# Two graph-attention layers on eight cores: bias and b loaded on SyncE's queue, joint roots, y negated on ScalarE, new order of work

**Trace summary.** The page is one execution under the profiler, slowest core; times in us unless marked ns, Lnnn a source line. Parts: engine busy times, 40 slices in busy tenths (PEclk is TensorE's granted clock), DMA queues, the critical chain, the costliest instruction groups (busy, mean ns, idle before and its releaser), DMA issues.

```text
span 117.6 us, 3222 instructions; the slowest of 8 cores (116.9 to 117.6 us)
## 1 busy us (share of the span) xinstructions
PE 102.9 (87%) x1018; PEld 85.1 (72%) x1018; DVE 103.0 (88%) x271; ACT 86.2 (73%) x212; POOL 58.1 (49%) x67
## 2 busy tenths in 40 slices
PE   0085999999999799999977978999999999999970
PEld 0054355849597699999977956899997958779970
DVE  0459999999799989879999868999999899999952
ACT  1544999999979999999999988969696544444000
POOL 5072684892191079999019492999980050000000
PEclk9999999999999999999999999999999999999998
DMA  3599999999999999999930774058995023000002
GB/s 56 97 249 309 289 241 264 248 284 204 331 346 342 235 305 293 257 223 143 113 42 0 109 89 30 0 45 56 79 66 36 3 6 45 0 0 6 0 0 89
DMA packets 13540, 16.26 MB, mean 138 GB/s; under 512 B 4947, under 2 KB 11476, under 8 KB 12500
## 3 DMA queue, kind: packets, MB, share of 16 engines
q1 hardware_dynamic: 6704, 12.78, 37.8%
q0 software_dynamic: 6528, 3.15, 28.4%
q10 hardware_dynamic: 292, 0.13, 0.4%
HBM read 18.94 MB, written 0.26 MB: 163 GB/s over the span
## 4 chain that ended last, share of the span: by engine, by line
PE 58%; DMA 14%; SPq 10%; issue 5%; DVE 5%; ACT 5%; DVEq 0%; ACTq 0%
DMA adj<-adjT 14%; PE O L494 9%; PE S L466 8%; PE O L499 8%; PE S L467 8%; PE S L468 8%; PE O L503 8%; PE O L501 8%; SPq L335 4%; SPq L341 2%; SPq L338 2%; DVE rows L739 2%; SPq L347 1%; PE T L425 1%; ACT wts L626 1%
## 5 line engine op out<-in xcount | busy, mean ns | idle before, releaser
L626 ACT ACTIVATE wts<-S,key_scale 128x256 f32<-128x256 f32 (+1 forms) x96 | 44.9, 569 | 12.4 <-PE S L468 7.7
L1059 POOL TENSOR_TENSOR roots<-moments,neg_half 128x4 f32<-128x4 f32 (+1 forms) x17 | 18.2, 1081 | 20.9 <-DVE squares_x L768 13.5
L867 DVE TENSOR_TENSOR wts<-adj,wts 128x1024 f32<-128x1024 f32 x22 | 26.5, 1221 | 2.3 <-ACT wts L633 1.4
L466 PE MATMUL S<-q_T,keys 128*128 128x256 f16 (+1 forms) x92 | 28.0, 305 | 0.5 <-ACT wts L626 0.5
L468 PE MATMUL S<-q_T,keys 128*128 128x256 f16 (+1 forms) x92 | 28.0, 305 | 0.0
L467 PE MATMUL S<-q_T,keys 128*128 128x256 f16 (+1 forms) x92 | 28.0, 305 | 0.0
L503 PE MATMUL O<-vals,wts_lo 128*128 128x129 f16 x160 | 27.9, 219 | 0.0
L499 PE MATMUL O<-vals,wts 128*128 128x129 f16 x160 | 27.9, 221 | 0.0
L501 PE MATMUL O<-vals,wts 128*128 128x128 f16 x160 | 27.8, 218 | 0.0
L1059 POOL TENSOR_TENSOR key_scale<-y_ss,neg_half 128x4 f32<-128x4 f32 x8 | 19.8, 2656 | 11.7 <-DVE y_ss L823 11.7
L873 DVE TENSOR_TENSOR wts_lo<-wts 128x1024 f16<-128x1024 f32 x20 | 23.9, 1220 | 0.3
(11 more groups left out here) (91 smaller groups left out, 131.3 us busy)
## 6 DMA issues: line engine op xcount, KB each, us to landing
adj<-adjT SPq DMA_DIRECT2D x8, 1024.0 KB, 16.4
y_rows<-y_keys SPq DMA_DIRECT2D x8, 256.0 KB, 9.1
keys<-yT POOLq DMA_DIRECT2D x16, 128.0 KB, 9.0
rows<-x_keys SPq DMA_DIRECT2D x7, 256.0 KB, 7.5
vals<-y_keys POOLq DMA_DIRECT2D x8, 128.0 KB, 8.5
out<-x_res SPq DMA_DIRECT2D x1, 192.0 KB, 2.0
x_res<-x_own SPq DMA_DIRECT2D x1, 128.0 KB, 3.6
x_res<-x_own SPq DMA_DIRECT2D x1, 64.0 KB, 2.1
```

What stands on the lines that cost most here:

```text
L466: nc.tensor.matmul(o, k[:, 0, :], q[:, 0, :], start=True, stop=False)
L626: last = nc.scalar.activation(e[:, c], S[i % 2][:, c], ACT.Exp if layer else ACT.Tanh, scale=key_scale[layer][:, t0 + j:t0 + j + 1])
L867: nc.vector.tensor_tensor(tiles(wts[i % SLOTS]), a, tiles(e), ALU.mult).then_inc(wts_ready, 1)
L1059: nc.gpsimd.tensor_tensor(out_, in_, neg_half[:, 0:in_.shape[1]], ALU.pow).then_inc(ready, 1)
```

**Timings so far.**

| | before |
|---|---|
| time, median of 3 runs | 119.96 us (119.55 to 120.42) |
| the profiled execution: its own time | 119.16 us |
| its span on the slowest core | 117.6 us |
| TensorE busy | 102.9 us, 87% |
| VectorE busy | 103.0 us, 88% |
| ScalarE busy | 86.2 us, 73% |
| GpSimd busy | 58.1 us, 49% |
| DMA | 16.26 MB, mean 138 GB/s |

**Reference program.**

```python
def layer0(x, A_shape, W, bias, b):
    y = norm(x, axis=-1, keepdims=True)
    A = x @ x.T / (y @ y.T)
    A = exp(tanh(A * b / 8.0) * 8.0) * A_shape
    A = A / sum(A, axis=-1, keepdims=True)
    return (A @ x) @ W.T + bias

def layer1(x, y, adj):
    cos = l2norm(x) @ l2norm(y).T
    P = softmax(cos + (1.0 - adj) * -1e10, axis=-1)
    return 0.5 * (P @ y) + 0.5 * x

h = maximum(layernorm(x), 0.0)          # x, y: 4096 x 128, adj: 4096 x 4096
x = x + layer0(h, adj, W, bias, b)
h = maximum(layernorm(x), 0.0)
x = x + layer1(h, y, adj)
```

**Patch.**

- b and bias were loaded on ScalarE's queue at its start. They are now loaded on SyncE's queue, behind group 1 of x, and TensorE spreads them before its first turn of keys.
- For groups 1 to 4 of x, one instruction of GpSimd takes both roots (128x8 in place of two of 128x4). It waits for variance and length; who needed the layernorm's root of such a group now waits for both.
- The eight negations of y rows move from VectorE to ScalarE, with a semaphore for each group.
- Every engine has a new order. Two casts of y (`split_y`) and one negation come at ScalarE's start, the second y group's squares stay there, and the loads are issued in another order.

```diff
 TENSOR_AT = dict(
-    turn_keys=[0, 4, 6, 9, 10, 21, 25, 26],
-    spread_rows=[1],
+    turn_keys=[1, 4, 7, 8, 11, 22, 25, 27],
+    spread_rows=[0],
     turn_q0=[2, 3],
     turn_att=[40, 46],
     project=[41, 47],
-    turn_q1=[45, 52],
+    turn_q1=[45, 53],
...
 SCALAR_AT = dict(
...
-    copy_keys=[2, 8, 11, 15, 16, 34, 38, 41],
+    copy_keys=[7, 10, 15, 19, 22, 35, 39, 42],
     square_own=[0, None],
     make_q0=[1, None],
-    copy_q0=[3, 5],
-    split_q0=[4, 6],
+    copy_q0=[4, 6],
+    split_q0=[3, 11],
...
-    split_y=[28, 29, 31, 55, 59, 61, 62, 66],
-    square_y=[7, 9, 32, 57, 58, 60, 67, 76],
-    copy_att=[54, 63],
-    copy_att_T=[56, 65],
-    split_q1=[64, 71],
+    split_y=[5, 8, 57, 59, 63, 75, 78, 79],
+    negate_y=[9, 55, 61, 69, 76, 85, 87, 88],
+    square_y=[2, 12, 28, 34, 60, 62, 64, 68],
+    copy_att=[56, 65],
+    copy_att_T=[58, 67],
+    split_q1=[66, 74],
...
 VECTOR_AT = dict(
-    mask=[27, 40, 41, 42, 47, 52, 55, 63, 68, 74, 75, 78, 80, 82, 83, 86, 116, 119, 122, 123, 124, 127, 131,
-        132, 133, 135, 137, 139, 143, 145, 146, 149],
+    mask=[28, 35, 39, 42, 46, 53, 61, 62, 70, 72, 73, 74, 76, 78, 79, 82, 110, 113, 117, 118, 121, 122, 125,
+        126, 129, 130, 131, 134, 137, 138, 141, 142],
...
-    square_x=[None, 8, 26, 28, 48, 60, 61, 62],
+    square_x=[None, 17, 22, 31, 38, 55, 59, 66],
...
-    negate_yT=[58, 59, 70, 76, 77, 95, 96, 101],
+    negate_yT=[51, 67, 80, 87, 94, 95, 98, 101],
-    negate_y=[69, 71, 72, 98, 99, 102, 104, 114],
-    sum_1=[87, 107],
+    negate_y=[None, None, None, None, None, None, None, None],
+    sum_1=[83, 97],
...
 POOL_AT = dict(
-    rstd_x=[4, 5, 6, 7, 12, 13, 14, 15],
+    rstd_x=[2, None, None, None, None, 7, 8, 11],
     inv_own=[0, 1],
-    inv_x=[None, 3, 8, 10, 16, 21, 23, 24],
-    cast_yT=[2, 9, 11, 17, 18, 19, 20, 22],
-    add_yT=[25, 26, 31, 34, 35, 42, 46, 52],
-    add_y=[27, 28, 29, 37, 44, 45, 48, 49],
-    inv_y=[30, 32, 33, 38, 39, 47, 50, 51],
+    inv_x=[None, 3, 4, 5, 13, 18, 19, 21],
+    cast_yT=[6, 9, 10, 12, 14, 15, 16, 17],
+    add_yT=[22, 26, 28, 31, 36, 42, 43, 46],
+    add_y=[24, 29, 38, 39, 44, 45, 47, 48],
+    inv_y=[20, 23, 25, 27, 32, 34, 40, 41],
...
 DMA_AT = dict(
-    load_x=[None, 0, 1, 4, 5, 7, 8, 10],
-    load_adj=[6, 12, 13, 15, 16, 17, 19, 20],
-    load_w=[9],
-    load_y=[2, 3, 11, 14, 18, 21, 22, 23],
+    load_x=[None, 0, 4, 5, 6, 8, 10, 12],
+    load_adj=[9, 11, 15, 16, 17, 20, 21, 22],
+    load_rows=[1],
+    load_w=[14],
+    load_y=[2, 3, 7, 13, 18, 19, 23, 24],
...
+        both = lambda g: g > 0 and centred(g)
+        rstd_done = lambda g: (x_inv, g) if both(g) else (x_rstd, count(lambda k: not both(k), g))
...
+            def load_rows():
+                sp.dma_start(row_in[:, D:D + 1], b.rearrange("(a d) -> a d", a=1)).then_inc(const_in, 16)
+                sp.dma_start(row_in[:, 0:D], bias.rearrange("(a d) -> a d", a=1)).then_inc(const_in, 16)
...
+            def negate_y(g):
+                act.wait_ge(y_hi, g + 1)
+                nc.scalar.activation(vals[1][:, 1, group(g), 0:D], vals[1][:, 0, group(g), 0:D], ACT.Copy,
+                                     scale=-1.0).then_inc(y_negated[g], 1)
...
             act.dma_start(x_res[:, 1, :], x_own[1]).then_inc(own_in[0], 16)
-            act.dma_start(row_in[:, D:D + 1], b.rearrange("(a d) -> a d", a=1)).then_inc(const_in, 16)
-            act.dma_start(row_in[:, 0:D], bias.rearrange("(a d) -> a d", a=1)).then_inc(const_in, 16)
...
             def add_y(g):
-                pool.wait_ge(y_negated, count(rows_by_dma, g))
+                pool.wait_ge(y_negated[g], 1)
...
             def inv_x(g):
-                pool.wait_ge(x_ss[g], 1)
-                inverse_root(roots[:, g, 1, :], moments[:, g, 1, :], x_inv)
+                if both(g):
+                    pool.wait_ge(x_var, g + 1)
+                    pool.wait_ge(x_ss[g], 1)
+                    inverse_root(roots[:, g, :, :], moments[:, g, :, :], x_inv)
+                else:
+                    pool.wait_ge(x_ss[g], 1)
+                    inverse_root(roots[:, g, 1, :], moments[:, g, 1, :], x_inv)
```

More of the change, by code:

```diff
@@ L43 @@
 TENSOR_AT = dict(
-    scores=[5, 7, 8, 11, 12, 14, 15, 18, 19, 23, 28, 29, 31, 33, 34, 36, 48, 49, 50, 51, 54, 55, 57, 58, 60, 62,
-        63, 66, 67, 70, 72, 73],
-    turn_keys=[0, 4, 6, 9, 10, 21, 25, 26],
-    spread_rows=[1],
+    scores=[5, 6, 9, 10, 12, 14, 15, 17, 21, 23, 26, 28, 31, 32, 34, 36, 48, 49, 50, 51, 54, 56, 57, 59, 60, 62,
+        63, 67, 69, 70, 73, 74],
+    turn_keys=[1, 4, 7, 8, 11, 22, 25, 27],
+    spread_rows=[0],
     turn_q0=[2, 3],
@@ L50 @@
     project=[41, 47],
-    turn_q1=[45, 52],
-    products=[13, 16, 17, 20, 22, 24, 27, 30, 32, 35, 37, 38, 39, 42, 43, 44, 53, 56, 59, 61, 64, 65, 68, 69,
-        71, 74, 75, 76, 77, 78, 79, 80],
+    turn_q1=[45, 53],
+    products=[13, 16, 18, 19, 20, 24, 29, 30, 33, 35, 37, 38, 39, 42, 43, 44, 52, 55, 58, 61, 64, 65, 66, 68,
+        71, 72, 75, 76, 77, 78, 79, 80],
     keep_warm=[None, None, None, None],
@@ L57 @@
 SCALAR_AT = dict(
-    weights=[10, 13, 14, 17, 19, 23, 24, 27, 35, 36, 42, 43, 45, 48, 49, 52, 68, 69, 70, 72, 73, 74, 75, 77, 78,
-        79, 80, 81, 82, 83, 84, 85],
-    exps=[12, 18, 20, 21, 22, 25, 26, 37, 39, 40, 44, 46, 47, 50, 51, 53, None, None, None, None, None, None,
+    weights=[13, 14, 17, 20, 21, 24, 29, 30, 37, 38, 43, 44, 47, 48, 50, 53, 70, 71, 72, 73, 77, 80, 81, 82, 83,
+        84, 86, 89, 90, 91, 92, 93],
+    exps=[16, 18, 23, 25, 26, 27, 31, 32, 40, 41, 45, 46, 49, 51, 52, 54, None, None, None, None, None, None,
@@ L61 @@
         None, None, None, None, None, None, None, None, None, None],
     rectify_x=[None, None, None, None, None, None, None, None],
-    split_x=[None, None, None, None, None, None, 30, 33],
+    split_x=[None, None, None, None, None, None, 33, 36],
     square_x=[None, None, None, None, None, None, None, None],
-    copy_keys=[2, 8, 11, 15, 16, 34, 38, 41],
+    copy_keys=[7, 10, 15, 19, 22, 35, 39, 42],
     square_own=[0, None],
     make_q0=[1, None],
-    copy_q0=[3, 5],
-    split_q0=[4, 6],
+    copy_q0=[4, 6],
@@ L70 @@
+    split_q0=[3, 11],
     split_yT=[None, None, None, None, None, None, None, None],
     negate_yT=[None, None, None, None, None, None, None, None],
-    split_y=[28, 29, 31, 55, 59, 61, 62, 66],
-    square_y=[7, 9, 32, 57, 58, 60, 67, 76],
-    copy_att=[54, 63],
-    copy_att_T=[56, 65],
-    split_q1=[64, 71],
-    store=[None, 86],
+    split_y=[5, 8, 57, 59, 63, 75, 78, 79],
+    negate_y=[9, 55, 61, 69, 76, 85, 87, 88],
+    square_y=[2, 12, 28, 34, 60, 62, 64, 68],
+    copy_att=[56, 65],
@@ L78 @@
+    copy_att_T=[58, 67],
+    split_q1=[66, 74],
+    store=[None, 94],
 )
 VECTOR_AT = dict(
-    mask=[27, 40, 41, 42, 47, 52, 55, 63, 68, 74, 75, 78, 80, 82, 83, 86, 116, 119, 122, 123, 124, 127, 131,
-        132, 133, 135, 137, 139, 143, 145, 146, 149],
-    low=[None, None, None, None, None, None, None, None, None, None, None, 79, 81, None, 84, 88, 118, 121, 125,
-        126, 128, 129, 134, 138, 140, 141, 142, 144, 147, 148, 150, 151],
+    mask=[28, 35, 39, 42, 46, 53, 61, 62, 70, 72, 73, 74, 76, 78, 79, 82, 110, 113, 117, 118, 121, 122, 125,
+        126, 129, 130, 131, 134, 137, 138, 141, 142],
@@ L85 @@
+    low=[None, None, None, None, None, None, None, None, None, None, None, 75, 77, None, 81, 84, 112, 115, 119,
+        120, 123, 124, 127, 128, 132, 133, 135, 136, 139, 140, 143, 144],
     stats_own=[0, 2],
-    stats_x=[None, 5, 10, 15, 21, 32, 33, 38],
-    var_x=[12, 13, 19, 20, 34, 36, 37, 44],
+    stats_x=[None, 5, 11, 12, 21, 29, 34, 37],
+    var_x=[6, 7, 15, 24, 32, 36, 40, 41],
     shift_x=[None, None, None, None, None, None, None, None],
     centre_own=[1, 3],
-    centre_x=[None, 6, 14, 23, 24, None, None, None],
@@ L91 @@
-    norm_x=[None, None, None, None, None, 49, 50, 51],
+    centre_x=[None, 9, 14, 18, 25, None, None, None],
+    norm_x=[None, None, None, None, None, 47, 48, 49],
     square_own=[None, 4],
-    square_x=[None, 8, 26, 28, 48, 60, 61, 62],
[L94 to L100, removed]
+    square_x=[None, 17, 22, 31, 38, 55, 59, 66],
@@ L101 @@
+    ones_x=[13, 27, 45, 50, 63, None, None, None],
+    low_keys=[None, 19, 26, 33, 43, 57, None, None],
+    low_x=[None, None, None, None, None, None, 56, 58],
+    scale_x=[16, 23, 30, 44, 54, 60, 65, 71],
+    take_rows=[10],
+    make_q0=[None, 8],
+    low_q0=[20],
     square_y=[None, None, None, None, None, None, None, None],
-    max_y=[46, 66, 85, 97, 103, 105, 111, 136],
+    max_y=[52, 64, 68, 69, 89, 99, 106, 108],
     low_yT=[None, None, None, None, None, None, None, None],
-    negate_yT=[58, 59, 70, 76, 77, 95, 96, 101],
+    negate_yT=[51, 67, 80, 87, 94, 95, 98, 101],
@@ L105 @@
     low_y=[None, None, None, None, None, None, None, None],
-    negate_y=[69, 71, 72, 98, 99, 102, 104, 114],
-    sum_1=[87, 107],
[L108 to L118, removed]
```

(57 more changed lines are left out.)

**After the run.** The kernel now needs 1.3% more time.

| | before | after |
|---|---|---|
| time, median of 4 runs each | 119.75 us (118.97 to 120.42) | 120.95 us (120.58 to 121.81) |
| after against before | | 1.0131, 95% interval 1.0086 to 1.0176 |
| the profiled execution: its own time, and its span on the slowest core | 119.16 us, 117.6 us | 121.81 us, 120.3 us |
| spans of the eight cores | 116.9 to 117.6 us | 117.4 to 120.3 us |

What follows compares the result with a forecast made beforehand. The prediction took loads and a VectorE, ScalarE and TensorE relay to bound the head, and almost all TensorE from about 41 us, except the passage between layers. +1.0 - 1.0 - 0.7 = -0.7 us took 119.96 to 119.3 us, range 117.4 to 121.3 us.

Steps and rivals of the forecast that it cites:

- Bias behind x delays the first turn to 8.8 us, and first scores by 1.0 us: Head: bias and b behind x group 1 push the first key turn from 6.4 to 8.8 us; first scores 1.0 us later.
- Two y casts and one negation go into ScalarE's early idle time: ScalarE's start: two casts of 0.62 us each, one on the chain at 35.55 us, and one negation fill idle time.
- This gives about 1.0 us back in the middle: The gain claimed for moving y casts and a negation into ScalarE's early idle time: about 1.0 us.
- adj lands where it did; SyncE no longer stands before adj 6 and 7: The adj transfer awaited until 29.84 us lands about as before; SyncE's hold until 33.96 us goes; nothing counted.
- VectorE loses eight negations, which shortens the passage by 0.7 us: Passage between the layers: VectorE loses negations of 0.34 us; four or five there may shorten it by 0.7 us.
- Joint roots save 0.4 us each, off the path: GpSimd: a joint root saves perhaps 0.4 us against two of 1.13 us, off the path.
- The rival that was named: ScalarE doesn't recover 1.0 us at the head; negations add 0.5 us in the passage: 121.4 us; slower by over 1%: 0.23.

**Why the prediction was wrong.**

**The measured outcome and its main cause.** The kernel became 1.3% slower (ratio 1.0131, interval 1.0086 to 1.0176), 120.95 us against 119.75 us, where 0.6% faster was forecast. The cause is a head that brings the first mask 2.0 us later (20.7 us against 18.6 us, mean of the cores); from there the end follows by a fixed 93.9 to 94.2 us on every core, so no later slack takes it up. In the mean of the profiled cores the loss is 1.4 us: 2.0 us up to the first mask, 1.0 us won from there to the end of layer 0, and 0.4 us lost behind it. Split at the first weights instead, it is 1.2 us lost, 0.2 us won and 0.4 us lost. The forecast had 1.0 us lost, 1.0 us won and 0.7 us won. Of the 2.0 us, 1.2 us are there at the first weights (0.9 us at the first scores): TensorE's queue waits for bias, and ScalarE's queue squares y group 0 before it copies the query. The two are nearly level. Bias came last on four cores, y on three, and on one they came level; on seven of the eight the two were less than 0.7 us apart. With either taken away alone the kernel was still 1.2% slower than the kernel before. On the core where y landed latest, ScalarE stood until 10.6 us, and that core alone set the profiled execution's time (120.3 us, against a median of 118.1 us). Putting only these squares in front of the query in the kernel before cost 1.9%, with y landing later than in the changed kernel; giving it the whole new head, with y loaded earlier, cost 0.9%. Taking both the squares and the wait for bias out of the changed kernel's way left it 0.7% over the kernel before (interval 0.3 to 1.0%), where it had been 1.3% on another chip, and 1.2% on the same chip with the squares alone taken away. So the head is the main cause by these runs, and accounts for about half of the loss. Of the other half, 0.4 us lie in a stretch that no change of the head touched, from the end of layer 0 on.

**"Bias behind x delays the first turn to 8.8 us, and first scores by 1.0 us".** Right in kind and, for the scores, in size: TensorE waited for bias until 6.6 to 8.05 us, the turn came at 8.7 us on the core that the forecast had read and at 7.9 us in the mean, and first scores were 0.9 us later in the mean. What was wrong is that the sum stopped there. It took the first scores for the whole head and bias for the only load in front of the query; the first mask came 2.0 us later, and the slowest core, held by y, began its scores at 13.9 us, 2.4 us behind the latest core of before.

**"Two y casts and one negation go into ScalarE's early idle time".** This step failed. The idle time was real, but the first y work placed in it, four squares of group 0, came ahead of the copies of the query. The forecast named the casts and overlooked that. The load of y was issued at 3.3 us before and at 3.5 to 3.6 us after. Before, ScalarE needed it at 10.3 to 11.5 us and never had to wait; the old trace has it landing 5.5 to 6.7 us behind its issue, at 8.8 to 10.0 us, well behind the idle time into which its squares were then moved. In the changed kernel ScalarE needed it at 6.8 to 6.9 us, and its squares began at 7.5 to 10.6 us. The first exp's place behind the second step's weights was overlooked as well; first weights to first mask grew from 4.1 to 4.9 us.

**"This gives about 1.0 us back in the middle".** The size fits only by where one starts to count. From the first mask to the end of layer 0 the changed kernel takes 1.03 us less, but its first mask comes 0.80 us later behind the first weights, and from the first weights to the end of layer 0 only 0.2 us are won. That the move itself helps is shown: putting the casts and the negation back into the middle made first mask to end 1.3 us longer. The rest of the new order took most of that gain back before the first mask.

**"adj lands where it did; SyncE no longer stands before adj 6 and 7".** VectorE waited for no adj in the changed kernel. It shows the other side of slack, though: in the kernel before VectorE waited for adj on six of the eight cores, for 0.2 to 1.3 us in all, and the end did not depend on the start (first weights from 13.5 to 15.3 us, ends from 113.0 to 113.8 us without order). That slack was counted on neither side. With only the squares of y put first, the kernel before had used it up: no core waited for adj, and on seven of eight the end followed the first weights by 97.8 us.

**"VectorE loses eight negations, which shortens the passage by 0.7 us".** This step failed too, with the wrong sign: 0.4 us lost for 0.7 us won. From the end of layer 0 to the end the changed kernel takes 53.0 us, not 52.65 us, and it does so in each of six variants of it, while three variants of the kernel before keep 52.65 us. On ScalarE a negation takes 624 ns and not 338 ns. Whether the negations or another part of the new order make these 0.37 us was not isolated.

**"Joint roots save 0.4 us each, off the path".** They take 1884 ns against twice 1131 ns, a saving of 0.38 us. GpSimd's wait for VectorE goes on.

**The rival that was named** (ScalarE doesn't recover the late start, and the negations lengthen the passage; 121.4 us) was close to what happened, with 0.5 us in the passage where 0.4 us were lost, and 1.0 us at the head where 2.0 us were lost, less 1.0 us that the middle did give.

The Trainium skill, page "TensorE: Matmul & The Clock Gate", section "Architectural detail: the array is 16× 32×32, not 1× 128×128", says that ScalarE and VectorE take their queues strictly in order. The traces agree: the query was ready for ScalarE at 9.2 us on the slow core and was copied at 11.78 us, directly behind the squares.

**What stays open.** Taking both waits away left 0.7%. In the mean of the profiled cores the end came 0.5 us later than in the kernel before, and 0.4 us of that lie behind the end of layer 0. In front of it, the first mask came 1.4 us later behind the first weights, as the first exp now stands behind another step's weights and VectorE has more in front of its mask, and 1.3 us were won behind that mask. None of these was changed alone, and the squares moved to VectorE added 0.9 us of its work there. That bias and b cost two issues on SyncE's queue ahead of adj was seen to matter in the kernel before (0.8%, with 1.8 us of waiting for adj), not in the changed one. Which share the negations have was not tried.

**What to carry to other kernels.**

Work moved into an idle slot of an in-order engine brings its own wait along: before pricing it, ask when its input lands on the slowest core, and what stands behind it. Where nobody waited for it in the old trace, its time from issue to landing still stands there (here 5.5 to 6.7 us). Where the end follows an early event by a constant on all cores, that event is what to watch, and the slowest of eight landings counts, not the mean. Slack in front of a DMA wait is spent once: when the wait is gone, by a change or by a late start, every further delay at the start counts.

**What the runs showed that was not expected.**

- The landing of one 256 KB load scattered much over the eight cores of one execution. In the changed kernel the squares that waited for y began at 7.5 to 8.9 us on seven cores and at 10.6 us on one; in the kernel before with its squares first, at 8.6 to 10.8 us.
- Moving a load to an idle queue did not make the head faster. With y group 0 on ScalarE's queue its squares began at 6.8 to 7.4 us and not at 7.5 to 10.6 us, but the spread of bias on the other queue came at 7.0 to 8.85 us, not at 6.6 to 8.05 us, and the time was no better (ratio 1.0173). With bias on ScalarE's queue as well, group 1 of x came later in its turn: VectorE started on it at 8.0 to 9.7 us and not at 6.3 to 7.8 us, and it set the first scores on all eight cores.
- Two issues of 4 and 512 bytes took 0.58 and 0.30 us of SyncE's queue. With the order of the query and the mask untouched, loading them there behind x, and spreading them before the first turn of keys, made the kernel before 0.8% slower.
